# One order for all engines over three images, gray made in place, and new counts of spare products in a two-layer ViT tower

## The chip, the cores and the metric

One core of a Trainium2 chip runs the kernel. The metric is the device time of one execution in microseconds. Engines are named as in the profile: PE (TensorE products), PEld (its weight loads), DVE (VectorE), ACT (ScalarE), POOL (GpSimd) and SP (SyncE, which here only issues DMAs).

## What is computed

Eight images of 3x256x256 go through a tower of depth two. The rows of an edge image are the tokens: 256 tokens of width 256 per image, 16 heads of width 16.

```python
gray = einsum('bchw,c->bhw', x, (0.2989, 0.587, 0.114))
h = abs(scharr(gray)).sum(axis=1) / 2                 # (8, 256, 256)
h = h + proj(softmax(q k^T / 4) v)                    # of layernorm(h), 16 heads
h = h + einsum('bsi,oi->bso', layernorm(h), ternary(w) * scale)
f = lambda d: exp(d @ proj_mat.T * d.shape[-1]**-0.25 - max + 1e-4)   # 64 features
h = h + proj(f(q) (f(k)^T v) / (f(q) sum f(k)))       # of layernorm(h)
h = h + gated_ffn_int8(layernorm(h))                  # one scale over all tokens
```

The last line needs the largest magnitude over all tokens of all images, so it starts when every image has passed the rest.

## The kernel before

`per_image_layers` (lines 152 to 1413) does everything but the last line for one image after the other; `gated_feed_forward` (from 1416) is the last line. In `per_image_layers` each engine has its own hand-written function `step(i)`: a list of calls whose image is `i` plus or minus an offset, so one step of an engine holds work of several images. `run_steps(engine, step, behind, ahead)` (line 85) unrolls the first and last steps and puts the middle ones in a loop. `present(i)` tells which offsets exist. The order in a step is the order on the engine; semaphores alone tie the engines together.

Work on one image, with the lines that the prediction's steps touch:

- **Gray and edges.** ACT scales the red plane (`gray_red`, 901), DVE adds green and blue (`gray`, 627) and leaves the result in `gpad`; SP writes it to DRAM and reads it back in strips (`write_padded`, `read_columns`); PE convolves (`conv`, line 1096), ACT takes magnitudes and DVE adds the two maps (`tokens`, line 647).
- **Layer norm** at four sites: statistics on DVE (659, 663), rstd on POOL (536, 538), the application on DVE (669, `norm_apply`).
- **Queries and keys.** PE multiplies (1120), ACT adds the bias (931). Each float is split in three bf16 parts, the high one by ACT (937), the others by DVE (`split_high`, `split_middle`, `split_low`, 690 to 699). SP stacks six products' parts above one another, six DMAs for queries and six for keys per layer (`stack0` 385, `stack1` 390), each part when it is ready.
- **Softmax attention (layer 0).** `row_scores` (1163) puts four heads of 128 tokens into one of two PSUM buffers `score[0]`, `score[1]`; DVE takes their row maxima (`score_max`, 719), eight groups per image. The maxima are split, turned by PE (1145), copied by ACT (941, tile `mt`) and appended to the query stack by a DMA of SP (418). `column_scores` (1194) then gives the shifted scores in the same two buffers, ACT takes the exponent (`softmax_exp`, 948), PE multiplies by the values (`attend`, 1177), turns the heads (1206), DVE divides (`normalise`, 749 to 755), PE turns and projects (1078, 1128) and DVE adds the residual (`residual`, 763).
- **Ternary layer.** One product (1128, weights `wtern`) and DVE's `ternary_residual` (769).
- **Linear attention (layer 1).** `features` (1225) uses the two score buffers a third time: DVE takes the queries' maxima (`query_max`, 727), then for keys the maximum (732) and `kp` (734) out of the buffer. `query_features` (1237) uses them a fourth time, read by ACT (957, `qp`). `key_values` (1256) and `linear_heads` (1277) are products in other banks.

`PLACE` says which of the two spare PSUM banks (`bank[0]`, `bank[1]`), or `heads_out` (4), each small product takes. A buffer is refilled by PE when its last reader has counted its semaphore: `Buffer.fill` keeps who that was.

```python
    def fill(self, pe, i, reader, per, count, lag):
        if self.note:
            s, p, k, ago = self.note
            pe.wait_ge(s, (i - ago) * p + k)
        self.note = (reader, per, count, lag)
        return self.tensor
```

For the last image alone, `keep_busy(dst, n)` (1066) puts `n` spare products of an identity before some steps of PE; their results are never read. In the first images' time the int8 weights of the last layer are rounded on DVE (`round_weights(0..2)`, 601: gate, up, down), turned by PE (`turn_weights`) and the small and ternary weights made ready (`weights`, 775).

## Time and profile before

| what | us |
|---|---|
| median of 3 runs | 528.72 (525.76 to 528.86) |
| the profiled execution's own time | 528.75 |
| its span in the trace | 526.9 |
| PE busy, share of the span | 449.6 (85%) |
| PEld busy | 300.3 (57%) |
| DVE busy | 397.5 (75%) |
| ACT busy | 250.2 (47%) |
| POOL busy | 72.2 (14%) |
| mean granted clock of PE | 0.955 |

A row of the trace names the line, the engine and the operation, then what is written and read (`score<-ks,qs`), the tile's shape, and in brackets how long the engine had stood idle and which engine's result ended it. A granted clock of 1.00 is 2.4 GHz, one of 0.5 is 1.2 GHz.

### The profile page before, as it was taken

The page shows a single profiled execution, that of the slowest core. Times are in us where ns is not written, and L with a number is a line of the kernel's source. Part 1 is how long each engine was busy: PE and PEld are TensorE (multiplying, and loading weights), DVE is VectorE, ACT ScalarE, POOL GpSimd, SP SyncE. Part 2 cuts the span into 40 slices and gives each one's busy share as a digit, 9 for nine tenths or more (in the row PEclk, how much of TensorE's full clock was granted, in tenths as well). Part 3 has the DMA queues.
Part 4 walks back from the last instruction along what each step waited for, and adds up shares of the span by engine and source line. Part 5 has one row for each costly group of instructions (what it writes and reads, how often), then busy time and mean ns, then how long its engine had stood idle before and what let it go on. Part 6 is the DMA issues. An engine that isn't in the chain of part 4 may idle for free. (4 is left out here: it accounts for less than half of the span.)

```text
span 526.9 us, 10466 instructions
## 1 busy us (share of the span) xinstructions
PE 449.6 (85%) x3977; PEld 300.3 (57%) x3981; DVE 397.5 (75%) x777; ACT 250.2 (47%) x345; POOL 72.2 (14%) x119
## 2 busy tenths in 40 slices
PE   5887797789899979979997997999898787878785
PEld 1453364557566757756774775677575464433344
DVE  1357495875888899789889978878977547389977
ACT  1120462266347436634843673384355432248683
POOL 6000101010102010210201021020201101013300
PEclk9996797899799999989999998999999998999999
DMA  3749418137305812740581272044022022000004
GB/s 110 183 136 271 155 43 162 61 97 183 110 1 143 198 49 77 178 132 0 141 193 52 74 177 76 0 124 120 4 71 54 1 64 60 1 0 1 0 21 140
DMA packets 52004, 48.27 MB, mean 92 GB/s; under 512 B 6402, under 2 KB 51204, under 8 KB 51972
## 3 DMA queue, kind: packets, MB, share of 16 engines
q1 hardware_dynamic: 51918, 47.79, 34.6%
q8 instruction: 21, 0.34, 0.3%
q14 instruction: 11, 0.09, 0.1%
q10 hardware_dynamic: 54, 0.05, 0.0%
HBM read 18.03 MB, written 4.21 MB: 42 GB/s over the span
## 5 line engine op out<-in xcount | busy, mean ns | idle before, releaser
L719 DVE TENSOR_REDUCE negm<-score 128x4 f32<-128x1024 f32 x64 | 75.9, 1219 | 15.8 <-PE score L1163 15.2
L948 ACT ACTIVATE pt<-score 128x1024 f32<-128x1024 f32 x64 | 61.9, 1022 | 14.3 <-PE score L1194 13.0
L1120 PE MATMUL bank<-xt,wqkv 128*128 128x256 f32 x256 | 62.8, 395 | 1.6 <-ACT xt L919 1.6
L1163 PE MATMUL score<-ks,qs 96*128 96x256 bf16 x256 | 42.0, 302 | 20.9 <-DVE kp L734 11.5
L1120 PEld LDWEIGHTS bank<-xt,wqkv 128*128 128x128 f32 x256 | 48.1, 195 | 14.7 <-issue 7.7
L547 POOL TENSOR_TENSOR hb<-h,bproj 128x512 f32<-128x512 f32 x16 | 20.9, 1305 | 215.3 <-DVE h L763 131.0
L1163 PEld LDWEIGHTS score<-ks,qs 96*128 96x128 bf16 x256 | 23.8, 106 | 36.8 <-DVE kp L734 13.2
L1194 PE MATMUL score<-qs,ks 99*128 99x256 bf16 x256 | 36.9, 284 | 7.0 <-DMA qs<-mt 5.6
L931 ACT ACTIVATE qkf<-bank,bqk 128x256 f32<-128x256 f32 x64 | 26.7, 468 | 31.2 <-PE bank L1120 31.0
L953 ACT ACTIVATE kp<-kp,small 128x1024 f32<-128x1024 f32 x16 | 18.4, 1150 | 41.3 <-DVE kp L734 41.3
L1128 PE MATMUL bank<-wproj,at 128*128 128x256 f32 x128 | 32.8, 401 | 4.5 <-ACT at L990 4.5
L1194 PEld LDWEIGHTS score<-qs,ks 99*128 99x128 bf16 x256 | 23.3, 100 | 21.5 <-issue 9.6
L1177 PE MATMUL heads_out<-pt,va 128*32 128x256 f32 x512 | 35.1, 393 | 0.0
L727 DVE TENSOR_REDUCE negm<-score 128x16 f32<-128x1024 f32 x16 | 18.9, 1220 | 20.6 <-PE score L1225 20.6
L536 POOL TENSOR_TENSOR vare<-mv,small 128x2 f32<-128x2 f32 x32 | 8.1, 253 | 175.1 <-DVE mv L663 175.1
L1128 PE MATMUL bank<-wqkv,xt 128*128 128x256 f32 x128 | 30.4, 380 | 0.5 <-ACT mt L941 0.5
L1128 PEld LDWEIGHTS bank<-wproj,at 128*128 128x128 f32 x128 | 24.1, 198 | 8.8 <-ACT at L990 5.9
L919 ACT ACTIVATE xt<-bank 128x512 f32<-128x512 f32 x24 | 14.3, 597 | 31.0 <-PE bank L1078 31.0
L911 ACT ACTIVATE columns<-heads_out 128x1024 f32<-128x1024 f32 x8 | 8.1, 1011 | 40.8 <-PE heads_out L1096 40.8
L957 ACT ACTIVATE qp<-score,small 128x1024 f32<-128x1024 f32 x16 | 17.0, 1110 | 22.1 <-PE score L1237 21.9
L1128 PEld LDWEIGHTS bank<-wqkv,xt 128*128 128x128 f32 x128 | 23.1, 190 | 3.2 <-ACT mt L941 0.6
L538 POOL TENSOR_TENSOR rstd<-vare,small 128x2 f32<-128x2 f32 x32 | 24.2, 755 | 2.5
(171 smaller groups left out, 853.2 us busy)
## 6 DMA issues: line engine op xcount, KB each, us to landing
qks<-parts SPq DMA_DIRECT2D x96, 128.0 KB, 2.4
xin<-in_x SPq DMA_DIRECT2D x8, 768.0 KB, 5.3
columns<-padded_gray SPq DMA_DIRECT2D x24, 256.0 KB
qs<-parts SPq DMA_DIRECT2D x48, 128.0 KB, 2.9
ks<-parts SPq DMA_DIRECT2D x48, 128.0 KB, 2.6
padded_gray<-gpad SPq DMA_DIRECT2D x8, 258.0 KB, 2.7
out_h<-hall SPq DMA_DIRECT2D x8, 256.0 KB, 2.1
wqkv<-in_L_attn_w_qkv SPq DMA_DIRECT2D x1, 768.0 KB, 6.8
```

Of the source, the lines that this page charges most:

```text
L538: g.tensor_tensor(rstd[k][:], vare[k][:], small[:, 2:4], ALU.pow).then_inc(rstd_done[k], 1)
L547: g.tensor_tensor(hb[L][:], h[2 * L][:], bproj[L][:].unsqueeze(1).to_broadcast([P, T, D]), ALU.add).then_inc(hb_done[L], 1)
L719: v.tensor_reduce(negm[0][:, t, n:n + 4], score[g % 2][:, :, :].rearrange("p a (b s) -> p (a b) s", b=2), AX.X, ALU.max, negate=True).then ...
L727: v.tensor_reduce(negm[1][:, t, :], feats[t], AX.X, ALU.max, negate=True).then_inc(smax[1], 1)
L931: a.activation(qkf[L][:, j, :], place(f"{'qk'[qk]}{L}")[:, c * S:(c + 1) * S], ACT.Identity, bias=bqk[L][:, j:j + 1], scale=0.25 if qk == ...
L948: a.activation(pt[:, g % 4].rearrange("p h t s -> p h (t s)"), score[g % 2][:, :, :], ACT.Exp).then_inc(exp_done, 1)
L953: a.activation(kp[:, g, :], kp[:, g, :], ACT.Exp, bias=small[:, 4:5]).then_inc(kexp, 1)
L1120: last = mm(dst[:, c * S:(c + 1) * S], wqkv[L][:, kc, col:col + P], xt[:, kc, :], start=(kc == 0), stop=(kc == KC - 1))
L1128: last = mm(dst[:, t * D:(t + 1) * D], lhs[:, kc, t * P:(t + 1) * P], w[:, kc, :], start=(kc == 0), stop=(kc == KC - 1))
L1163: last = mm(dst[:, j // 2, (j % 2) * S:(j % 2 + 1) * S], qs0[0:STACK, n, t * P:(t + 1) * P], ks0[0:STACK, n, :], start=True, stop=True)
L1177: last = mm(o_slots[VW * j:VW * (j + 1), r, :], va[0][:, kt, 4 * r + j, :], pt[:, g % 4, j % 2, kt, :], start=(kt == 0), stop=(kt == T - 1))
L1194: last = mm(dst[:, j, kt * S:(kt + 1) * S], ks0[0:AUG, n, kt * P:(kt + 1) * P], qs0[0:AUG, n, :], start=True, stop=True)
```

## The change

**The order.** Every engine's `step` is written anew, and the work of one image now lies over more steps: PE has steps 0 to 3 behind the image instead of -1 to 2, DVE -1 to 3 instead of -2 to 2, ACT 0 to 4, POOL 0 to 5, SP -2 to 2 instead of -4 to 0. `PLACE` is assigned anew. Row scores are issued one at a time with other products between, features between the column scores. On DVE, `round_weights(1)` stands behind the first feature place of the step (nothing of features exists then) and `round_weights(2)` behind `normalise(0, 0)` and the splits; `weights()` stands behind the splits of image 0. On SP, `load_x(2)` is issued ahead of image 0's stacks. The second image's convolution goes between its predecessor's sixth and seventh row scores.

**Gray in place.** `gray_r`, which was the tile `ao`, is gone; red is scaled within `xin`.

**Waits.** ACT's `high_parts` of layer 0 waits for all column scores of the image before; ACT's `gray_red` no longer waits for gray; `round_weights(2)` waits for the constants.

**Spare products of the last image** change their number: before the row scores 16 to 0, the maxima of layer 1 3 to 0, key values 14 to 3, and the rest as in the diff.

```diff
-PLACE = {"edges": 4, "turn0": 1, "q0": 1, "k0": 0, "v0": 1, "max0": 0, "heads0": 0,
...
+PLACE = {"edges": 4, "turn0": 1, "q0": 1, "k0": 1, "v0": 1, "max0": 1, "heads0": 1, "proj0": 0, "turn1": 1,
...
             def step(i):
                 here = present(i)
...
+                if here[1] and here[2] and not first(i + 1):
+                    load_x(i + 2)
+                if here[0]:
+                    stack_part(i, 0, 0, 0)
+                    stack_part(i, 0, 0, 1)
+                if here[-2]:
+                    send_max(i - 2, 1)
...
-            run_steps(nc.sync, step, 0, 4)
+            run_steps(nc.sync, step, 2, 2)
...
                 if k == 2:
+                    dve.wait_ge(consts, N_CONST)
...
-                v.scalar_tensor_tensor(gray_r[:], xin[:, 2:4, :], GRAY[1], gray_r[:], ALU.mult,
+                v.scalar_tensor_tensor(xin[:, 0:2, :], xin[:, 2:4, :], GRAY[1], xin[:, 0:2, :], ALU.mult,
...
+                if here[-1] and first(i - 1):
+                    round_weights(2)
+                if here[-3]:
+                    norm_stats(i - 3, 3)
                 if here[-1]:
                     residual(i - 1, 0)
+                if here[0] and first(i):
+                    weights()
+                if here[-1]:
+                    norm_stats(i - 1, 1)
                 if here[0]:
                     values(i, 0)
...
-            run_steps(nc.vector, step, 2, 2)
...
+            run_steps(nc.vector, step, 3, 1)
...
-                if later(b):
-                    act.wait_ge(gray_done, b * 2)
-                a.activation(gray_r[:], xin[:, 0:2, :], ACT.Copy, scale=GRAY[0]).then_inc(gray_red_done, 1)
+                a.activation(xin[:, 0:2, :], xin[:, 0:2, :], ACT.Copy, scale=GRAY[0]).then_inc(gray_red_done, 1)
...
                 act.wait_ge(qk_f32[L], b * 4 + piece(L, k).stop)
+                if L == 0 and later(b):
+                    act.wait_ge(st_ps, b * GROUPS)
...
+            def conv_second(i, k):
+                for o in range(2):
+                    conv(i, k + 1, o)
...
-                if last_image(i + k) and site == 1:
-                    keep_busy(dst[:, :], 14)
+                if last_image(i + k) and site > 0:
+                    keep_busy(dst[:, :], (5, 8)[site - 1])
...
-                        if last_image(b):
-                            keep_busy(dst[:, 0, :], 16)
...
-                    keep_busy(place("heads1"), 4)
+                    keep_busy(place("heads1"), 3)
...
+                    if last_image(b):
+                        keep_busy(dst[:, 0, :], 2)
...
-                        keep_busy(dst[:, 0, :], 4)
+                        keep_busy(dst[:, 0, :], 8)
...
-                    keep_busy(dst[:, :], 14)
+                    keep_busy(dst[:, :], 3)
...
-                    keep_busy(heads_out[:, 0, :], 4)
+                    keep_busy(heads_out[:, 0, :], 2)
...
-                    keep_busy(dst[:, :], 5)
+                    keep_busy(dst[:, :], 4)
...
-                    keep_busy(bank[0][:, :], 16)
+                    keep_busy(score[0][:, 0, :], 16)
...
-            run_steps(nc.tensor, step, 2, 1)
+            run_steps(nc.tensor, step, 3, 0)
```

In the order below, a row is one group of equal instructions: line, operation, what is written and read (a number behind a tile is its buffer), shape and count. The lines of the changed kernel are its own, some 15 to 45 higher.

PE before, from the end of one image's attention to the next image's row scores (`L1194` column scores, `L1177` attend, `L1225` features, `L1163` row scores):

```order
L1194 MATMUL score0<-qs0,ks0 128x256 x4
L1194 MATMUL score1<-qs0,ks0 128x256 x4
L1177 MATMUL heads_out<-pt,va0 32x256 x8
L1120 MATMUL bank1<-xt,wqkv0 128x256 x4
L1225 MATMUL score0<-pms,qks1 128x64 x16
L1225 MATMUL score1<-pms,qks1 128x64 x16
L1177 MATMUL heads_out<-pt,va0 32x256 x8
L1120 MATMUL bank0<-xt,wqkv0 128x256 x4
L1206 MATMUL heads_out<-ident,outt 128x128 x8
L1128 MATMUL bank1<-wqkv0,xt 128x256 x4
L1225 MATMUL score0<-pms,qks1 128x64 x16
L1145 MATMUL bank0<-identb,mpart1 128x128 x2
```

PE now, the same place (`L1238` column scores, `L1221` attend, `L1271` features):

```order
L1238 MATMUL score0<-qs0,ks0 128x256 x4
L1117 MATMUL bank1<-ident,xn_tokens 128x128 x4
L1238 MATMUL score1<-qs0,ks0 128x256 x4
L1271 MATMUL score0<-pms,qks1 128x64 x16
L1221 MATMUL heads_out<-pt,va0 32x256 x8
L1271 MATMUL score1<-pms,qks1 128x64 x16
L1238 MATMUL score0<-qs0,ks0 128x256 x4
L1168 MATMUL bank1<-xt,wqkv0 128x256 x4
L1271 MATMUL score0<-pms,qks1 128x64 x16
L1238 MATMUL score1<-qs0,ks0 128x256 x4
L1191 MATMUL bank0<-identb,mpart1 128x128 x2
L1221 MATMUL heads_out<-pt,va0 32x256 x16
```

The features stood together behind the last column scores; now each stands between two column scores or attends, and each takes over a buffer that ACT's exp has just read.

PE before, at the place where `kp` is read out and the row scores begin:

```order
L1225 MATMUL score1<-pms,qks1 128x64 x16
L1128 MATMUL bank0<-wproj0,at 128x256 x4
L1096 MATMUL heads_out<-columns,wconv 32x256 x16
L1163 MATMUL score0<-ks0,qs0 128x256 x4
L1163 MATMUL score1<-ks0,qs0 128x256 x4
L1078 MATMUL bank0<-ident,xn 128x128 x4
L1256 MATMUL bank1<-kp,va1 32x64 x32
L1163 MATMUL score0<-ks0,qs0 128x256 x4
L1163 MATMUL score1<-ks0,qs0 128x256 x4
```

PE now, from the last features to the row scores (`L1271` features, `L1250` turned heads, `L1283` query features, `L1207` row scores):

```order
L1271 MATMUL score1<-pms,qks1 128x64 x16
L1168 MATMUL bank1<-xt,wqkv0 128x256 x4
L1250 MATMUL heads_out<-ident,outt 128x128 x8
L1117 MATMUL bank1<-ident,ao 128x128 x4
L1283 MATMUL score0<-qks1,pms 64x256 x8
L1176 MATMUL bank0<-wproj0,at 128x256 x4
L1176 MATMUL bank1<-wqkv0,xt 128x256 x4
L1302 MATMUL bank0<-kp,va1 32x64 x32
L1207 MATMUL score0<-ks0,qs0 128x256 x4
L1117 MATMUL bank1<-ident,xn 128x128 x4
L1207 MATMUL score1<-ks0,qs0 128x256 x4
L1207 MATMUL score0<-ks0,qs0 128x256 x4
```

Two groups stood between the second key features and the first row scores, which came in pairs; now seven groups stand between, and other products stand between the row scores.

DVE before, in the fill, behind gray of image 2 (`L611` to `L624` `round_weights(2)`, `L690` to `L699` splits, `L749` and `L755` `normalise(0, 0)`):

```order
L637 SCALAR_TENSOR_TENSOR gpad<-xin,ao 128x2x256
L611 TENSOR_REDUCE ffn_dscale<-xall 128x2
L613 TENSOR_SCALAR ffn_dscale<-ffn_dscale 128x2
L615 RECIPROCAL ffn_winv<-ffn_dscale 128x2
L618 TENSOR_SCALAR xall<-xall,ffn_winv 128x704 x2
L621 TENSOR_SCALAR xall<-xall 128x1408
L624 TENSOR_SCALAR xall<-ident,ffn_dscale 128x128 x2
L690 TENSOR_TENSOR qkf0<-qkf0,parts0 128x512
L695 CAST parts0<-qkf0 128x512
L699 TENSOR_TENSOR parts0<-qkf0,parts0 128x512
L749 RECIPROCAL rec0<-heads_out 128x32
L755 TENSOR_TENSOR ao<-heads_out,rec0 128x512
```

DVE now, behind the first splits of image 1's queries (`L766` and `L772` `normalise(0, 0)`, `L707` to `L716` splits, `L627` to `L641` `round_weights(2)`, `L780` the residual):

```order
L766 RECIPROCAL rec0<-heads_out 128x32
L772 TENSOR_TENSOR ao<-heads_out,rec0 128x512
L707 TENSOR_TENSOR qkf0<-qkf0,parts0 128x512
L712 CAST parts0<-qkf0 128x512
L716 TENSOR_TENSOR parts0<-qkf0,parts0 128x512
L627 TENSOR_REDUCE ffn_dscale<-xall 128x2
L629 TENSOR_SCALAR ffn_dscale<-ffn_dscale 128x2
L631 RECIPROCAL ffn_winv<-ffn_dscale 128x2
L634 TENSOR_SCALAR xall<-xall,ffn_winv 128x704 x2
L637 TENSOR_SCALAR xall<-xall 128x1408
L641 TENSOR_SCALAR xall<-ident,ffn_dscale 128x128 x2
L780 TENSOR_TENSOR h1<-bank0,hb0 128x512
```

The rounding of the third weight stood ahead of the normalisation and now stands behind it and the splits.

## Rows read from the trace of the kernel before

**Rows 1.** Busy time by stage: length, PE, PEld, DVE, ACT, POOL, PE clock, DMA share, GB/s.
```profile
40.96:93.19 52.23, 42.67 (x301) 24.15 (x300) 35.75 (x72) 18.44 (x24) 4.39 (x6) 0.77 0.62 154
...
187.93:233.51 45.58, 41.70 (x435) 30.38 (x434) 40.34 (x81) 25.10 (x37) 6.99 (x10) 1.00 0.44 112
233.51:280.45 46.94, 42.89 (x436) 31.60 (x434) 40.38 (x82) 25.20 (x37) 6.99 (x10) 0.96 0.42 108
...
372.95:463.73 90.78, 76.07 (x773) 51.02 (x772) 57.35 (x121) 36.03 (x49) 7.85 (x14) 0.98 0.14 37
463.73:526.90 63.17, 48.22 (x280) 25.26 (x284) 54.37 (x84) 42.46 (x49) 10.19 (x8) 1.00 0.10 34
```

**Rows 2.** Waits of DVE, 187.93 to 233.51 (total us, times, longest).
```profile
DVE negm L727 <- PE score L1225: 1.9, 1, 1.9
DVE xall L669 <- POOL rstd L538: 0.7, 1, 0.7
DVE h L763 <- PE bank L1128: 0.4, 1, 0.4
DVE negm L719 <- PE score L1163: 0.4, 1, 0.4
DVE h L647 <- issue: 0.3, 1, 0.3
DVE kvd L744 <- PE bank L1264: 0.2, 1, 0.2
```

**Rows 3.** Waits of PE, same stretch.
```profile
PE score L1163 <- DVE kp L734: 2.4, 1, 2.4
```

**Rows 4.** Timeline of PE (start, us, operation, idle before and its releaser).
```profile
233.01 0.61 PE L1163 MATMUL score<-ks,qs 96*128 96x256 bf16 x4 [2.36 <-DVE kp L734]
```

**Rows 5.** Busy time by stage, behind that wait.
```profile
234.20:237.70 3.50, 3.50 (x74) 2.85 (x73) 2.14 (x3) 1.72 (x3) 0.00 (x0) 0.52 0.00 0
```

**Rows 6.** Timeline of SP, stacks of image 0 (start, us of issue).
```profile
29.74 4.84 SPq L385 DMA_DIRECT2D qs<-parts  x6
34.63 3.84 SPq L385 DMA_DIRECT2D ks<-parts  x6
```

**Rows 7.** Busy time by stage, weights' loads.
```profile
40.00:60.00 20.00, 14.59 (x83) 6.32 (x83) 11.85 (x18) 1.40 (x2) 1.33 (x2) 0.74 1.01 276
```

**Rows 8.** DMA issues on the page (KB each, us to landing).
```profile
xin<-in_x SPq DMA_DIRECT2D x8, 768.0 KB, 5.3
```

**Rows 9.** Timeline of PE in the fill.
```profile
60.45 1.87 PE L1194 MATMUL score<-qs,ks 99*128 99x256 bf16 x8 [3.59 <-DMA qs<-mt]
...
75.75 1.04 PE L1206 MATMUL heads_out<-ident,outt 128*128 128x128 f32 x8
...
81.52 1.09 PE L1078 MATMUL bank<-ident,ao 128*128 128x128 f32 x4 [3.01 <-DVE ao L755]
83.34 3.75 PE L1128 MATMUL bank<-wproj,at 128*128 128x256 f32 x8 [0.73 <-ACT at L990]
87.03 2.08 PE L1096 MATMUL heads_out<-columns,wconv 102*32 102x256 f32 x32
```

**Rows 10.** Timeline of DVE in the fill.
```profile
74.14 1.61 DVE L611 TENSOR_REDUCE ffn_dscale<-xall 128x2 f32<-128x1408 f32 x1
...
78.12 0.47 DVE L624 TENSOR_SCALAR xall<-ident,ffn_dscale 128x128 f32<-128x128 f32 x2
...
80.30 0.35 DVE L749 RECIPROCAL rec<-heads_out 128x32 f32<-128x32 f32 x1
```

**Rows 11.** Timeline of DVE in the drain.
```profile
409.53 0.69 DVE L763 TENSOR_TENSOR h<-bank,hb 128x512 f32<-128x512 f32 x1 [1.24 <-PE bank L1128]
```

**Rows 12.** Costliest groups on the page (busy, mean ns, idle before).
```profile
L948 ACT ACTIVATE pt<-score 128x1024 f32<-128x1024 f32 x64 | 61.9, 1022 | 14.3 <-PE score L1194 13.0
...
L727 DVE TENSOR_REDUCE negm<-score 128x16 f32<-128x1024 f32 x16 | 18.9, 1220 | 20.6 <-PE score L1225 20.6
```

**Rows 13.** Timeline of PE, one feature product.
```profile
223.63 0.63 PE L1225 MATMUL score<-pms,qks 96*128 96x64 bf16 x16
```

More of the change, by code:

```diff
@@ L85, in run_steps @@
 def run_steps(engine, step, behind, ahead):
+    if behind + 1 >= IMG - ahead:
+        for i in range(-ahead, IMG + behind):
+            step(i)
+        return
     for i in range(-ahead, behind + 1):
@@ L98, in first, with second @@
     return isinstance(b, int) and b == 0
-def last_step_but(n, i):
-    return isinstance(i, int) and i == IMG + 1 - n
+def second(b):
+    return isinstance(b, int) and b == 1
 class Buffer:
@@ new lines, in step @@
+                if here[0] and first(i):
+                    load_x(1)
+                if here[-2]:
+                    stack_part(i - 2, 1, 0, 1)
+                    stack_part(i - 2, 1, 0, 2)
+                    stack_part(i - 2, 1, 1, 0)
+                if here[-1] and first(i - 1):
+                    stack_projection()
+                if here[-2]:
+                    stack_part(i - 2, 1, 1, 1)
+                if here[0] and first(i):
+                    early_weights()
+                if here[1]:
+                    write_padded(i + 1)
@@ L837, in step @@
                 if here[0]:
-                    score_max(i, (5, 6, 7))
+                    score_max(i, (5,))
+                    score_max(i, (6,))
+                if here[-2]:
+                    key_values(i - 2)
+                if here[0]:
+                    score_max(i, (7,))
                     split_max(i, 0)
+                if here[1] and first(i + 1):
+                    scale_key_bias()
+                if here[-3]:
+                    norm_apply(i - 3, 3)
                 if here[1]:
@@ L855, in step @@
-                if here[-1]:
-                    split_high(i - 1, 1, 1)
-                    split_middle(i - 1, 1, 1)
-                    split_low(i - 1, 1, 1)
-                if here[-2] and not last_step_but(1, i):
-                    residual(i - 2, 1)
-                    norm_stats(i - 2, 3)
-                if here[2]:
-                    gray(i + 2)
-                if here[-2] and not last_step_but(1, i):
-                    norm_apply(i - 2, 3)
-                    largest(i - 2)
@@ L1028, in step @@
+                if here[-1] and first(i - 1):
+                    clip_exponents()
+                if here[-3]:
+                    key_exp(i - 3, 0)
+                if here[-2]:
+                    heads_turned(i - 2, 0)
+                if here[-3]:
+                    key_exp(i - 3, 1)
+                if here[-2] and first(i - 2):
                     turned_weights()
-                if here[-1]:
-                    turned(i - 1, 1)
+                if here[-3]:
+                    query_exp(i - 3, 0)
```

420 lines of the change are left out of this document (220 added, 200 removed).

## Prediction, made before the changed kernel ran

> **What bounds the kernel now.** I read the busy time by stage first. The stages are cut at the start of each image's first row maximum on DVE (line 719), so the distance between two cuts is what one image costs. The reader should see three regimes in [rows 1]: a fill (40.96 to 93.19, 52.23 us for one image), six steps from 93.19 to 372.95 (279.76 us, 46.63 each on average), and a drain of 90.78 us. The last stretch, from 463.73 on, is the gated layer, whose code the change leaves alone; I cost it at nothing. In an even step (187.93 to 233.51, 45.58 us) PE is busy for 41.70 and DVE for 40.34, ACT for 25.10. Two engines are nearly full and neither is quite full, so the step is set by how they wait for each other.
>
> Second, the waits of one even step, engine by engine. DVE loses 1.9 us at its first feature maximum, waiting for PE, and 0.7 us for POOL's rstd; the other four are 0.4 or less [rows 2]. All six sum to 3.9, so DVE needs 45.58 - 3.9 = 41.7 us for its own work with its gaps. PE loses 2.4 us to DVE's kp, in one place [rows 3]. The two waits belong together: PE holds its feature products back until DVE reaches them, then a row score finds the buffer that kp still reads.
>
> Third, the PE row at that place and the clock behind it. At 233.01 PE resumes after 2.36 us [rows 4], and in the 3.5 us that follow the granted clock is 0.52, which is the lower level of 1.2 GHz [rows 5]. That half clock falls into the next step, and the odd steps are just 46.94 - 45.58 = 1.36 us longer, at a mean clock of 0.96 against 1.00 [rows 1].
>
> **The change, part by part.** *The steady step.* No arithmetic is added or taken out, so busy times stay; what can go is waiting. DVE: the four feature maxima and the kp additions now stand before and among the splits of layer 0, and PE issues the feature products between the column scores, while DVE works on layer 1's splits and on gray. The 1.9 us wait goes. The next claim there is `key_max(i-2, 0)`: its product stands behind the seventh exp on the same buffer, so some wait can stay, and I keep all the small ones of [rows 2] for it. Of the rstd wait of 0.7 I leave 0.4, the size of those: `norm_apply(i-3, 3)` now stands some dozens of instructions behind its statistics, but `norm_apply(i-1, 1)` has only `values(i, 0)` between. Sum for an even step: 45.58 - 1.9 - 0.3 = 43.4. PE: between the last key features and the next row score now stand seven groups of products (turned heads, projection, value product and others) where two stood, several us against the 2.4 us that DVE needs for a maximum and a kp piece, so the 2.36 goes: 45.58 - 2.36 = 43.2. The two engines' sums agree, and I take the later one, 43.4. The half clock came behind the 2.36 us wait [rows 4, 5]; without the wait I expect most of the 1.36 us of the odd steps to go too, and leave 0.2 per step. That gives **43.6 us** a step, 3.03 less than 46.63. Bounds: not under 41.7, what DVE needs; above, an order whose waits replace the old ones stays at 46.63 (a worse one is the slower rival).
>
> What is late next: on PE the column scores behind the maxima's DMA row and, on SP, the stacks. SP issues six pieces in 3.84 us [rows 6]; 24 pieces per image are some 16 us of issue in a step of 43, spread out now, so I cost them at nothing; if the last key piece is late the step stays near the old one, which is a rival.
>
> *The fill.* Four edits. (a) The splits of image 0 stand before `weights()`: the query pieces took 4.84 us to issue against 3.84 for the key pieces [rows 6], because the first split came late; 1.0 us goes. (b) `load_x(2)`, 768 KB, is issued ahead of image 0's stacks, while the queue has room, instead of at the head of the weights. The DMA engines are full from 40 to 60 at 276 GB/s [rows 7], so the 768 KB [rows 8] are 2.8 us of that stretch: the row of maxima for which PE waits 3.59 us [rows 9] lands 2.8 us sooner. (c) `round_weights(2)` runs on DVE from 74.14 to 78.5 [rows 10], in front of `normalise(0, 0)`, for which PE waits 3.01 us before 81.52 [rows 9]. It is moved behind the normalisation and the splits, where DVE would wait for the projection anyway. The 4.4 us do not come back in full: the heads are turned until 76.8 [rows 9], so the 80.30 of the normalisation [rows 10] can move by 3.5 us. (d) the second image's convolution, 2.08 us at 87.03 [rows 9], moves among the row scores of image 0, but the value product, as many products as the projection, now stands in its place behind the projection. It costs about half of the projection's 3.75 us [rows 9], 1.9, if the clock is back up by then (the fill's mean is 0.77, [rows 1]): a gain of 2.0 - 1.9 = 0.1. From the end of the normalisation PE takes 5.7 us to the end of the projection; DVE's splits and rounding in that time, 1.8 and 4.4, end 0.5 later, which the value product covers. Sum: 1.0 + 2.8 + 3.5 + 0.1 = **7.4 us**. Bounds: if the rounding is still waited for, 3.8; with all of its 4.4, 8.3. I take 7.4 since rows 9 and 10 place each piece.
>
> *The drain.* Until `residual(7, 0)` at 409.53 [rows 11], 36.58 us after the drain begins, the last image runs by the same order; at the steady step's proportion that is 36.58 x 3.03 / 46.63 = **2.4 us**. The 54 us after it are one image's chain alone: each engine waits for the other, no order helps it, 0. The extra products' counts (16 fewer before the row scores, others up or down by 1 to 11) are run while PE waits; 0, if PE stays at the full clock as it does there (0.98 on average, [rows 1]).
>
> *Small ones, at nothing.* Gray in place takes away a wait of ACT, which is busy 25.10 of 45.58 us. The added wait in `high_parts` holds ACT until the column scores of the image before are done; behind it on ACT stand the second split's source and the exps, but ACT has just run the eighth exp, which needs the same scores. The wait on the constants in `round_weights(2)` was long met.
>
> **Sum.** 6 x 3.03 + 7.4 + 2.4 = 28.0. The profiled execution took 528.75 us (span 526.9); 528.75 - 28.0 = **501 us**. The median of the runs shown is 528.72, the same within 0.03.
>
> **The rivals.**
> *PE is no bound.* In [rows 1] PE's weight loads are busy 30.38 of 45.58 us, 67%, while its products show 91%; if the products' time is pipelining and shrinks whenever less waits, DVE alone sets the step at its need, 41.7 us. Then (46.63 - 41.7) x 6 = 29.6, the drain's share 3.9, the fill 7.4: 528.75 - 40.9 = **488**. Against it: DVE had waits of 0.4 and less at four places which no order takes away wholly. The Trainium skill, "Perfetto Trace Analysis", section "Identifying the Most-Contended Engine", says that matmul busy time is no measure of headroom and weight-load busy time is; by that rule PE has a third of the step free. The trace agrees on the 67%; it does not show PE faster at equal work.
>
> *The steady step stays.* The waits named go, others of their size take their place (the last stacked key rows land after PE wants them, or half clock returns in each step): step 46.63, drain unchanged, fill 7.4, **521**. For it: the two engines are at 91 and 88% and any new hand-over between them lands on both.
>
> *Nothing moves.* The fill is bound by the DMA backlog itself (queue full, share 1.01 in [rows 7]) and the step by the sum of PE's work: **528**, within 1%.
>
> *Slower: the score buffers become a chain.* Now column scores (read by ACT's exp, 1022 ns), features (0.63 us on PE) and feature maxima (1220 ns on DVE) [rows 12, 13] alternate on the same two buffers, where before all exps came first. If PE's products wait at each change of reader, all four maxima wait as the first one does now: 4 x 1.9 on DVE instead of one, so 45.58 + 3 x 1.9 = 51.3 less the 0.3 of rstd and without odd-step cost: 51.0. Six steps lose 6 x 4.4 = 26.4, the drain 3.4, the fill still gives 7.4: **551**. It decides from a step of 46.63 + 7.4 / 6.78 = 47.7 us on (6.78 is six steps and the drain's 0.78); against it, the products of other images stand between the changes.
>
> **How the numbers follow.** A measurement of this kernel can tell about 1% from no change. Forecast (501) 0.52; PE no bound (488) 0.12; steady step stays (521) 0.21; nothing moves (528) 0.07; slower (551) 0.08. Under 523.5, faster by over 1%, lie the first three: 0.85. Same 0.07, slower 0.08. The range reaches down to just above DVE's need alone, 490 (a step of 42 us), and up to the steady step that stays, 521; outside are the slower case, the case of no change and a part of the first rival, 0.2 together.
>
> **What would show it.** In the changed profile: steps of 43 to 44 us between the first row maxima of images, all alike; no wait of DVE above 1 us at the feature maxima, none of PE above 1 us at a row score; granted clock 1.00 there; first maximum of image 1 near 86; the normalisation of image 0 before the last rounding. I am wrong if the steps stay at 46 or more, if PE's new waits are for DMA rows of queries and keys, or if the gain comes from the fill alone.

## The result and the profile after

The changed kernel takes 508.12 us (median of 4 runs, 507.81 to 509.96) against 528.79 (4 runs, 525.76 to 529.03): a ratio of 0.9654, 95% interval 0.9609 to 0.970 (the two medians alone give 0.961). The forecast was 501 us with a range of 490 to 521. It gains 20.3 us of span (526.9 to 506.6) where 28.0 were forecast.

The stages of the changed kernel, cut as before at each image's first row maximum and, at the end, at the first DVE instruction of the last layer (length, then busy us and counts of PE, PEld, DVE, ACT, POOL, granted clock, DMA share, GB/s); they answer to [rows 1]:

```profile
40.77:85.91 45.14, 35.94 (x269) 22.25 (x268) 36.60 (x73) 17.63 (x23) 3.15 (x5) 0.89 0.65 172
...
264.30:308.76 44.46, 41.43 (x434) 30.29 (x434) 40.22 (x82) 24.89 (x36) 6.43 (x11) 1.00 0.38 98
...
353.26:443.44 90.18, 74.29 (x691) 49.41 (x691) 59.44 (x125) 34.21 (x48) 10.63 (x17) 0.96 0.14 37
```

The reader should compare lengths. The fill is 45.14 us, and the first row maximum of image 1 has moved from 93.19 to 85.91, 7.3 earlier. The six steps from there to 353.26 take 267.35, 12.4 less than before; they are now all alike (44.44 to 44.78) and at a clock of 1.00. The drain, cut in the same way in both kernels, was 90.8 and is 90.2. So 7.3 + 12.4 + 0.7 make the gain, against 7.4, 18.2 and 2.4 in the forecast: the fill came as forecast, a third of the steps' gain and most of the drain's did not come. The last layer, whose code is the same, took 63.2 in both profiles.

The waits of DVE in one step, 264.30 to 308.76 (total, times, longest; those left out are 0.4 or less), to be held beside [rows 2]:

```profile
DVE negm L744 <- PE score L1271: 1.8, 1, 1.8
DVE xn L686 <- POOL rstd L554: 0.5, 1, 0.5
...
```

And those of PE, beside [rows 3]:

```profile
PE bank L1117 <- DVE xn L686: 1.0, 2, 0.6
PE score L1238 <- DMA qs<-mt: 0.6, 1, 0.6
PE score L1207 <- DVE negm L736: 0.5, 1, 0.5
...
```

PE's wait of 2.4 us for `kp` is gone. DVE's wait for the first feature product is not: 1.8 us where 1.9 stood. Nothing in these lists explains why a step takes 44.5 us and not the 43.6 forecast, since each entry is small or was there before. What explains it, as an experiment below shows, is no wait but a duration. On POOL, the bias addition of layer 0 in one step (start, length):

```profile
271.81 1.27 POOL L563 TENSOR_TENSOR hb<-h,bproj 128x512 f32<-128x512 f32 x1
```

On DVE, the application of the third norm in the same step:

```profile
271.88 1.67 DVE L686 TENSOR_SCALAR xn<-h,mv,rstd 128x256 f32<-128x256 f32 x2
```

The same instruction in the kernel before:

```profile
196.75 0.73 DVE L669 TENSOR_SCALAR xn<-h,mv,rstd 128x256 f32<-128x256 f32 x2
```

The row holds two instructions. They take 1.67 us against 0.73, beginning 0.07 us behind POOL's addition and ending 0.47 behind its end. In the list of groups it hides as a mean (595 ns for one of five); in the waits it doesn't appear, for DVE counts as busy.

The drain has a hole of its own. PE in the last image's row scores:

```profile
358.86 0.63 PE L1283 MATMUL score<-qks,pms 99*64 99x256 bf16 x8 [1.11 <-DVE negm L736]
360.70 1.04 PE L1207 MATMUL score<-ks,qs 96*128 96x256 bf16 x4 [1.21 <-ACT qp L984]
```

and the stages that follow, with the clock in the third column from the end:

```profile
360.00:365.00 5.00, 4.30 (x19) 3.12 (x20) 5.00 (x6) 1.24 (x2) 1.96 (x3) 0.51 0.00 0
365.00:370.00 5.00, 5.00 (x28) 3.35 (x28) 3.83 (x12) 1.59 (x4) 0.00 (x0) 0.81 0.00 0
```

For the other images a convolution stands in those two places. The last image has none, PE waits 1.1 and 1.2 us, and the clock falls to the lower level, 1.2 GHz, from about 360 on.

### The profile page after: what moved, and what is told of

Read it like the earlier page. It is cut to its first block and busy times, and to the rows that moved or that the text cites. A ratio compares the mean times of both kernels' runs of the same rounds, so it can differ in the third digit from the quotient of the medians.

```text
span 506.6 us, 10358 instructions
## 1 busy us (share of the span) xinstructions
PE 432.5 (85%) x3952; PEld 289.3 (57%) x3952; DVE 399.8 (79%) x777; ACT 248.4 (49%) x345; POOL 70.1 (14%) x119
## 5 line engine op out<-in xcount | busy, mean ns | idle before, releaser
L736 DVE TENSOR_REDUCE negm<-score 128x4 f32<-128x1024 f32 x64 | 75.8, 1213 | 6.0 <-PE score L1207 5.5
L975 ACT ACTIVATE pt<-score 128x1024 f32<-128x1024 f32 x64 | 63.7, 1024 | 24.0 <-PE score L1238 22.9
L1168 PEld LDWEIGHTS bank<-xt,wqkv 128*128 128x128 f32 x256 | 46.9, 193 | 10.1 <-ACT xt L944 2.4
L1207 PE MATMUL score<-ks,qs 96*128 96x256 bf16 x256 | 39.6, 281 | 9.8 <-DVE negm L736 6.5
L1238 PE MATMUL score<-qs,ks 99*128 99x256 bf16 x256 | 36.9, 277 | 7.8 <-DMA qs<-mt 7.0
L1207 PEld LDWEIGHTS score<-ks,qs 96*128 96x128 bf16 x256 | 22.3, 99 | 25.1 <-DVE negm L736 11.5
L1221 PE MATMUL heads_out<-pt,va 128*32 128x256 f32 x512 | 34.9, 391 | 0.4 <-ACT pt L975 0.4
L1238 PEld LDWEIGHTS score<-qs,ks 99*128 99x128 bf16 x256 | 22.7, 98 | 18.1 <-issue 6.0
L707 DVE TENSOR_TENSOR qkf<-qkf,parts 128x512 f32<-128x512 f32 x32 | 22.0, 686 | 10.1 <-ACT parts L964 10.1
L1271 PEld LDWEIGHTS score<-pms,qks 96*128 96x128 bf16 x512 | 17.2, 98 | 13.5 <-issue 5.9
L1779 PE MATMUL gu<-xqT,ffn_wt 128*128 (+1 forms) x96 | 22.4, 380 | 1.8 <-DVE hid L1687 1.3
L686 DVE TENSOR_SCALAR xn<-h,mv,rstd 128x256 f32<-128x256 f32 x32 | 19.2, 641 | 5.7 <-POOL rstd L554 5.7
```

The lines of the kernel that those rows point to most:

```text
L686: v.tensor_scalar(dst, tokens_of(b, k, t), mv[k][:, t, 0:1], rstd[k][:, t:t + 1], ALU.subtract, ALU.mult).then_inc(ln_done[k], 1)
L707: v.tensor_tensor(qkf[L][:, piece(L, k)], qkf[L][:, piece(L, k)], parts[L][:, 0, piece(L, k)], ALU.subtract).then_inc(rest[L], 1)
L736: v.tensor_reduce(negm[0][:, t, n:n + 4], score[g % 2][:, :, :].rearrange("p a (b s) -> p (a b) s", b=2), AX.X, ALU.max, negate=True).then ...
L975: a.activation(pt[:, g % 4].rearrange("p h t s -> p h (t s)"), score[g % 2][:, :, :], ACT.Exp).then_inc(exp_done, 1)
L1168: last = mm(dst[:, c * S:(c + 1) * S], wqkv[L][:, kc, col:col + P], xt[:, kc, :], start=(kc == 0), stop=(kc == KC - 1))
L1207: last = mm(dst[:, j // 2, (j % 2) * S:(j % 2 + 1) * S], qs0[0:STACK, n, t * P:(t + 1) * P], ks0[0:STACK, n, :], start=True, stop=True)
```

## The experiments

All are edits of the changed kernel. Steps are read from the profiled run, between the first row maxima of neighbouring images. A time without a range is that of a single run. The times of one kernel vary by 2 us and more, by more than some of the effects, so the stages decide.

**Where does an added microsecond count?** My first theory after the result was a loop through DVE: split row maxima, their DMA row, five column scores with their exps, the first feature product, and DVE's work from there back to the row maxima. DVE's 1.8 us wait would then be slack. Two kernels put one more reduction on DVE, in two places:

```diff
                     split_low(i - 2, 1, 1)
+                    idle_work()
                     query_max(i - 2, 0)
```

where `idle_work` reduces a 128x1024 view of the identity into a tile that nobody reads.

> The changed kernel with one more reduction of 128x1024 elements on DVE (about 1.2 us, result never read) per image, just ahead of the first feature maximum, where DVE waited 1.8 us. Loop theory (a step is the loop from the split row maxima over their DMA row, five column scores and exps, the first feature product, and DVE's work back to the row maxima): DVE has slack there, so the wait falls from 1.8 to about 0.6, the step stays at 44.5 (within 0.2) and the time at 508 (507 to 510). Rival, DVE's work alone sets the step: each step 1.2 longer, 516 to 518. Rival, PE's work alone sets the step: 508 too.

```profile
263.24:307.54 44.30, 41.43 (x434) 30.30 (x434) 41.35 (x82) 24.83 (x36) 6.41 (x11) 1.00 0.37 98
```

```profile
DVE negm L748 <- PE score L1276: 0.6, 1, 0.6
```

The step is 44.30, no longer than without it, and the wait shrank from 1.8 to 0.6 by the 1.2 us added. The whole run took 510.97: the drain, into which two of the reductions fall, took 92.8 us against 90.2, at a clock of 0.94 against 0.96, and the last layer 64.6 against 63.2, at 0.97 against 1.00. How much of this is the reductions and how much the clock was not separated. The same call ahead of the first row maximum:

> The same extra reduction, 1.2 us per image, but ahead of the first row maximum, in the stretch between the feature maxima and the split row maxima. Loop theory: DVE is on the loop there, so every step grows by about 1.2, from 44.5 to 45.7, and the time by 8 to 10 to 516 to 518, with the wait at the feature maximum unchanged at 1.8. Rival, PE's work alone sets the step: 508 to 510. Rival, DVE's work alone: 516 to 518.

```profile
223.57:269.03 45.46, 41.43 (x435) 30.30 (x434) 41.26 (x82) 24.87 (x37) 6.42 (x11) 1.00 0.44 116
```

Here the step grows to 45.46, by 1.0 of the 1.2. (The time, 518.01, holds more: three of this run's six steps took 46.4 to 47.6 at a clock of 0.93 to 0.96.) So DVE sets the time at the row maxima and not at the feature maxima. This fits the loop, and it rules out that DVE's sum sets the step.

**Does moving DVE's work into the wait help?** If the loop went through DVE at the feature maxima, work moved from behind them into the wait would shorten it.

```diff
+                    values(i - 2, 1)
                     query_max(i - 2, 0)
...
-                    values(i - 2, 1)
                     query_max(i - 2, 1)
```

> The changed kernel with one call moved on DVE: the values of layer 1 (0.6 us) go from behind the first feature maximum to in front of it, into the wait of 1.8 us; their product on PE ends 4 us earlier. Loop theory: 0.6 us leaves the loop, the wait shrinks to 1.2, step 44.5 to 43.9, time 508 to 504 (503 to 505). Rivals, DVE's sum or PE's sum sets the step: no change, 507 to 509.

```profile
265.39:309.81 44.42, 41.43 (x434) 30.30 (x434) 40.31 (x82) 24.87 (x36) 6.40 (x11) 1.00 0.38 97
```

```profile
DVE negm L744 <- PE score L1271: 1.5, 2, 1.2
```

The first wait shrank by the 0.6 us moved, and the step stayed at 44.4; 510.97 us (509.54 to 512.97), no faster. My loop was wrong in this piece: from the features on it doesn't go through DVE. The second kernel moves the last norm's statistics too:

```diff
+                if here[-4]:
+                    norm_stats(i - 4, 3)
...
-                if here[-3]:
-                    norm_stats(i - 3, 3)
```

> As values_in_gap, and the last layer norm's statistics of the image before (1.1 us with their gaps on DVE), from behind the splits of layer 0 into the same wait, one step later; rstd, the application and the largest value follow one step later too. Loop theory: 1.7 us in all leaves the loop, the wait at the feature maximum nearly vanishes, step 44.5 to about 42.9 if PE lets it; PE's products and small waits then become the bound, so I expect 43.2 and a time of 499 (497 to 502); the drain may lose 1 of it. Rival, PE's work is the bound already: 506 to 509.

```profile
266.19:311.56 45.37, 41.43 (x434) 30.30 (x434) 41.22 (x82) 24.89 (x36) 6.39 (x10) 1.00 0.38 97
```

It became slower: 517.64 us (517.52 to 523.69), steps of 45.4. The reason was the best hint of the study. The last norm's rstd follows its statistics and leaves its place on POOL ahead of the other bias addition:

```diff
+                if here[-6]:
+                    rstd_of(i - 6, 3)
                 if here[-3]:
                     rstd_of(i - 3, 1)
-                if here[-5]:
-                    rstd_of(i - 5, 3)
                 if here[-4]:
                     add_bias(i - 4, 1, h2_done)
```

So that addition starts at once,

```profile
309.90 1.26 POOL L563 TENSOR_TENSOR hb<-h,bproj 128x512 f32<-128x512 f32 x1
```

and the second application of the norm on DVE is beside it,

```profile
309.98 1.66 DVE L686 TENSOR_SCALAR xn<-h,mv,rstd 128x256 f32<-128x256 f32 x2 [0.50 <-POOL rstd L554]
```

at 1.66 instead of 0.73, besides that of the third norm. There are two collisions in a step instead of one, and the step is 0.9 longer than with one, 1.8 longer than with none (below).

**The collision alone.** One call moved on POOL:

```diff
-                if here[-3]:
-                    add_bias(i - 3, 0, h0_done)
...
+                if here[-2]:
+                    add_bias(i - 2, 0, h0_done)
                 if here[-3]:
                     rstd_of(i - 3, 2)
```

> The changed kernel with one call moved on POOL: the bias addition of layer 0 (1.26 us, it reads and writes the on-chip memory) runs ahead of the rstd of the third norm instead of behind it, so that it lies beside DVE's row maxima and no longer beside the third application of the norm on DVE. In every step of the changed kernel that application took 1.67 us instead of 0.73, with the addition running at its side. Collision theory: the application is back at 0.73, each step loses 0.9 (44.5 to 43.6), time 508 to 502 (501 to 503). Rival, PE's work sets the step and the slow application is hidden: no change, 507 to 509.

```profile
129.99:175.23 45.24, 42.70 (x434) 31.41 (x434) 38.19 (x77) 24.88 (x36) 3.63 (x8) 0.96 0.40 106
262.41:305.96 43.55, 41.25 (x434) 30.35 (x434) 39.27 (x82) 24.89 (x36) 6.40 (x11) 1.00 0.40 100
```

```profile
269.99 0.74 DVE L686 TENSOR_SCALAR xn<-h,mv,rstd 128x256 f32<-128x256 f32 x2
```

```profile
DVE negm L744 <- PE score L1271: 1.9, 1, 1.9
```

The application takes 0.74 again, and the last four steps are 43.5 to 43.7, shorter by 0.9 to 1.1 each, with DVE's wait at the features still at 1.9. That shows the collision and its price. The time fell less than expected: 506.22 us (504.71 to 508.28), ratio to the kernel before 0.9625 (0.9571 to 0.9679), an interval that overlaps with the changed kernel's. The first two steps did not gain. In the first, both additions now run back to back beside the second application (127.39 to 129.92), and each holds one of its two instructions; the changed kernel has two collisions in that step as well (at 93.6 and 128.8), and both kernels take 44.4 to 44.5 for it. In the next, from 129.99, the collision is gone, but it took 45.24 at a clock of 0.96; PE had just waited 2.0 us for the held application. Whether that wait brought the clock down is not shown: other kernels had the lower clock in that step behind shorter waits.

**Which engine between the column scores and the projection?** Four spare products on PE per image, in two places: ahead of the turn of the linear heads, and ahead of the third turn of tokens, among the row scores.

```diff
                 if last_image(i + k) and L == 1:
                     keep_busy(dst[:, :], 4)
+                elif L == 1:
+                    keep_busy(dst[:, :], 4)
```

> The changed kernel with 4 spare products on PE (0.9 us) per image ahead of the turn of the linear attention's heads, between the column scores and the projection of the softmax attention. Theory of two stretches (PE sets the time from the first column score to that projection; DVE sets it from there through the row maxima): each step 0.9 longer, 44.5 to 45.4, time 508 to 514 (513 to 516). Rival, DVE alone sets the step: 508 to 510.

```profile
267.48:312.80 45.32, 42.29 (x438) 30.69 (x438) 40.34 (x81) 24.89 (x36) 6.42 (x11) 1.00 0.37 94
```

> The same 4 spare products (0.9 us) per image, but ahead of the third turn of tokens, among the row scores, where PE waits 0.6 us for DVE's application and 0.5 for a row maximum. Theory of two stretches: DVE leads there, so at most 0.3 per step, 508 to 510. Rival, the sum of PE's work sets the step: 513 to 516 as for the other place.

```profile
264.23:308.69 44.46, 42.07 (x438) 30.72 (x438) 40.19 (x81) 24.86 (x36) 6.40 (x11) 1.00 0.38 97
360.00:365.00 5.00, 3.99 (x27) 3.05 (x28) 4.99 (x6) 1.13 (x2) 1.92 (x2) 1.00 0.00 0
```

(The second row is a stretch of its drain, spoken of below.) PE was 0.9 and 0.6 us busier. In the stretch the step grew to 45.32 (514.25 us), among the row scores it stayed at 44.46 (506.56 us). So a step is two stretches: PE sets the time from the column scores to the projection, DVE from the projection through the norm and the row maxima, and each has slack in the other's stretch. (Each engine was tried at one place in either stretch; where exactly one stretch gives way to the other was not tried.) DVE's 1.8 us lies in PE's stretch and is worth nothing; PE's waits of 1.0 and 0.5 lie in DVE's.

**The hole in the drain.**

```diff
                     conv_ahead(i, 0, 0)
+                elif here[-1]:
+                    keep_busy(place("edges")[:, 0, :], 4)
```

and the same behind the second half of the convolution.

> The changed kernel with 4 spare products in each of the two places among the last image's row scores where a convolution stands for the other images and nothing for the last. There PE waited 1.1 and 1.2 us and then ran at a granted clock of 0.51 from 360 to 365 and 0.81 from 365 to 370. If those waits bring the clock down: clock 1.00 there, the drain 2 us shorter (89.8 to 87.8), time 506 (505 to 507). If the lower clock is hidden behind DVE or has another cause: no change, 508.

```profile
353.66:442.18 88.52, 73.37 (x699) 48.19 (x699) 59.33 (x125) 34.19 (x48) 10.61 (x17) 1.00 0.14 38
360.00:365.00 5.00, 3.66 (x25) 2.35 (x24) 5.00 (x7) 1.65 (x2) 2.13 (x3) 1.00 0.00 0
```

The clock stays at 1.00 and the drain is 88.52 against 90.18, 1.7 shorter. The time, 507.12, doesn't show it, since another step of this run (129.16 to 175.83) took 46.67 at a clock of 0.96. So the half clock is on the path and costs about 1.7. What brings it down is less clear: the kernel with spare products among the row scores kept both waits in its drain (1.11 and 1.21 us), had 4 spare products only behind them and more work on PE in the step before, and its clock stayed at 1.00 too (its second row above, and 88.5 us from 353.15 to 441.63). So the two waits alone don't bring it down, and the cause stays open; the drain of 88.5 in this kernel too supports the 1.7.

**The spare counts.** The old numbers in the new order (16 ahead of the row scores, 14 ahead of the second turn of tokens, 14 ahead of the key values, and the others):

```diff
+                        if last_image(b):
+                            keep_busy(dst[:, 0, :], 16)
...
-                    keep_busy(dst[:, :], (5, 8)[site - 1])
+                    keep_busy(dst[:, :], 14)
```

> The changed kernel with the last image's spare products at the numbers of the kernel before (16 ahead of its first row scores, 14 ahead of the second turn of tokens, 14 ahead of the key values and so on). I costed the new numbers at nothing. By the trace after, the old ones would stand on the path in the new order: 16 products are 3.6 us ahead of row scores for which PE has no wait there, 14 against 5 add 2.1 less a wait of 0.6, 14 against 3 add 2.5: the last step and the drain 5 to 7 longer together, 513 to 515. If they run in waits: 508.

```profile
352.61:449.12 96.51, 79.28 (x704) 52.01 (x704) 59.35 (x125) 34.22 (x48) 10.63 (x17) 0.93 0.13 34
```

515.60 us; the drain is 96.51, 6.3 longer, as expected, at a clock of 0.93 against 0.96. (The last layer took 64.7 here, 1.5 more.) The new counts belong to the new order. The drain is also 5.7 longer than the 90.8 of the kernel before, whose clock was 0.98: with the old numbers the new order made the drain longer, not shorter.

**The terms of the fill.** The third rounding back behind the second:

```diff
                     round_weights(1)
+                    round_weights(2)
...
-                    round_weights(2)
```

> The changed kernel with the third weight's rounding (4.4 us on DVE) back ahead of the first image's normalisation, behind the second rounding. Now DVE waits 1.5 us for the turned heads before that normalisation. My term (the rounding ahead delays the normalisation): first row maximum of image 1 from 85.9 to 88.8, 2.9 later, time 511 (510 to 512). Rival, the fill's length is set by PE and the DMA row: within 0.5 of 85.9, 508.

```profile
40.97:89.51 48.54, 37.00 (x269) 22.91 (x268) 36.62 (x73) 17.67 (x23) 3.09 (x5) 0.86 0.59 160
```

```profile
77.86 1.09 PE L1116 MATMUL bank<-ident,ao 128*128 128x128 f32 x4 [3.62 <-DVE ao L772]
```

The fill is 48.54, 3.4 longer, and PE waits 3.62 for the normalisation instead of 1.27, 2.4 longer. In all other kernels made from the changed one this wait is 1.26 or 1.27, so the 2.4 are the rounding's. The other 1.0 came with a lower clock (0.86 against 0.89), and fills scatter: in the ten kernels whose edits were not made for it, it took 42.6 to 45.2. So the term is there, between 2.4 and my 3.5. The time of 516.05 holds more than that: a step of 46.65 at a clock of 0.96, a drain 0.9 and a last layer 1.5 longer. The image load behind the stacks:

```diff
+                    load_x(2)
                     rest_of_weights()
...
-                if here[1] and here[2] and not first(i + 1):
+                if here[1] and here[2] and not first(i + 1) and not first(i):
                     load_x(i + 2)
```

> The changed kernel with the load of image 2 back at the head of the weights' loads, behind image 0's stacks. My term said that 768 KB at 276 GB/s is 2.8 us of a full queue and that the first image's column scores wait for its end: column scores from 58.2 to 61.0, first row maximum of image 1 2.8 later, 511. Since the loads now end at 54, before the row of maxima is issued at 55.1, I now expect that only what passes 55 counts: 1 to 2 us later, 509 to 510.

```profile
60.66 1.03 PE L1239 MATMUL score<-qs,ks 99*128 99x256 bf16 x8 [2.81 <-DMA qs<-mt]
```

The column scores wait 2.81 us for the row of maxima instead of 1.17, 1.6 longer. They start at 60.66 instead of 58.23, but 0.9 of these 2.4 us stood already at the first row maximum of image 0, whose stacks this edit can only bring earlier: it came at 41.65 in this run and at 40.77 in the other, and lies between 40.5 and 42.6 over all the kernels of this study. From that maximum to the column scores it is 19.0 against 17.5, 1.5 longer. That lies in the 1 to 2 that I expected here, not at the forecast's 2.8. (514.41 us; the next step, the drain and the last layer were 1.4, 1.0 and 1.5 longer.)

**The two gains together.**

> The two edits that gave something, together: the bias addition of layer 0 ahead of the third rstd on POOL, and 4 spare products in each of the two empty places of the last image. By the stages measured for each: steps 43.5 from the third image on (0.93 less in five steps, 4.6), the drain 1.7 less: 508.1 to about 502 (500 to 506). If the two share their gain, 504 to 506.

```profile
307.03:350.59 43.56, 41.26 (x434) 30.34 (x434) 38.06 (x79) 24.35 (x35) 6.38 (x11) 1.00 0.32 81
350.59:439.78 89.19, 74.84 (x699) 49.20 (x699) 58.41 (x125) 34.18 (x48) 10.58 (x17) 0.98 0.14 37
```

505.27 us (median of 6, 502.45 to 507.79), ratio to the kernel before 0.9599 (0.955 to 0.9647). Steps of 43.6 and a drain 1.0 shorter are there; the sum of 502 is not, mostly because the step of image 2 took 45.25 at a clock of 0.96 where 43.5 was expected. Just ahead of it stand both additions on POOL in one piece, and the norm application beside them:

```profile
127.93 2.53 POOL L563 TENSOR_TENSOR hb<-h,bproj 128x512 f32<-128x512 f32 x2
```

```profile
128.00 2.61 DVE L686 TENSOR_SCALAR xn<-h,mv,rstd 128x256 f32<-128x256 f32 x2 [0.50 <-POOL rstd L554]
```

It is the fastest median of the study, 2.9 us under the changed kernel's, but the kernel before, run beside it, was 2.7 faster too (526.14 against 528.79), and the intervals of the two ratios overlap. So its advantage is shown by the stages and not by the times.

## Why the prediction was right, and where it was not

**The fill, 7.4 forecast, 7.3 measured.** The largest piece was right and the three others were not; that the sum agrees within 0.1 is luck. In the trace after, on PE (beside [rows 9]):

```profile
28.91 1.99 PE L1168 MATMUL bank<-xt,wqkv 128*128 128x256 f32 x8 [1.01 <-ACT qkf L956]
...
45.99 3.59 PE L1135 MATMUL heads_out<-columns,wconv 102*32 102x256 f32 x32
...
58.23 1.03 PE L1238 MATMUL score<-qs,ks 99*128 99x256 bf16 x8 [1.17 <-DMA qs<-mt]
...
75.20 0.63 PE L1117 MATMUL bank<-ident,ao 128*128 128x128 f32 x4 [1.27 <-DVE ao L772]
```

and on DVE (beside [rows 10]):

```profile
50.16 2.35 DVE L736 TENSOR_REDUCE negm<-score 128x4 f32<-128x1024 f32 x2 [2.51 <-PE score L1207]
...
73.97 0.36 DVE L766 RECIPROCAL rec<-heads_out 128x32 f32<-128x32 f32 x1 [1.53 <-PE heads_out L1250]
...
76.76 1.61 DVE L627 TENSOR_REDUCE ffn_dscale<-xall 128x2 f32<-128x1408 f32 x1
```

Cut at the same places in both traces, the 7.3 are: 0.2 to the first row maximum of image 0, 2.0 from there to the column scores, 0.6 from there to the end of the turned heads, 3.5 from there to the turn of the normalised rows, 1.0 from there to the first row maximum of image 1. (a) The splits ahead of `weights()` were to give 1.0; the first maxima moved by 0.2 only (40.96 to 40.77), less than they scatter. The key product at 28.91 now waits 1.01 for ACT, because `PLACE` puts it in the bank of the query product: I had read the bank table and not priced it. (b) 2.8 forecast, 2.0 by the traces, 1.5 to 1.6 by the run that undoes it. (c) 3.5 forecast, 3.5 by the traces, 2.4 to 3.4 by its run; the rounding at 76.76 now lies behind the normalisation at 73.97. (d) 0.1 forecast: from the turn ahead of the projection to the first row maximum it was 11.67 and is 10.71, 1.0 better. The convolution put among the row scores has a price too: it ran 3.59 us at 45.99, and DVE waited 2.51 for the seventh row score (50.16). What the sum did not have is the clock: the fill's mean rose from 0.77 to 0.89, and how much of the 7.3 that gave was not separated. And one profile does not fix the fill to tenths, as the 42.6 to 45.2 of the ten other kernels show. (A slip: the fill's lower bound adds up to 3.9, not 3.8.)

**The steps, 43.6 forecast, 44.5 measured.** The step that failed is the line "No arithmetic is added or taken out, so busy times stay". A DVE instruction became 0.93 us longer, because the order put POOL's bias addition beside it. It did so in each of the six steps, twice in the first. Six times 0.93 is 5.6 of the 5.8 us that the steps fell short. The run without the collision gives back 4.0 of that, in the last four steps, which are then 43.5 to 43.7, the forecast within 0.1; in the first two it gains nothing, so for them the cause is not shown. The trace of before has both calls and both durations, and it has a collision of its own, which the prediction did not see:

```profile
210.51 1.28 POOL L547 TENSOR_TENSOR hb<-h,bproj 128x512 f32<-128x512 f32 x1 [5.11 <-DVE hall L763]
211.40 0.94 DVE L634 SCALAR_TENSOR_TENSOR ao<-xin,ao 128x512 f32<-128x512 f32 x1
212.47 1.15 POOL L538 TENSOR_TENSOR rstd<-vare,small 128x2 f32<-128x2 f32 x1
```

The first instruction of gray took 0.94 to 0.98 beside a bias addition of POOL, in every step from 139.86 to 326.01, where it takes 0.68 to 0.69 in the earlier ones and in the changed kernel (at 241.24). Behind it POOL's rstd took 1.15 instead of 0.70 beside gray's second instruction, and the 0.7 that DVE then waited for that rstd is the 0.7 of [rows 2]. The new order took this collision away and made a larger one.

The agreement at 43.5 is partly luck. "The 1.9 us wait goes" was wrong: five exps, the DMA row and the value product stand ahead of the first feature product, and the wait stayed at 1.8. It didn't matter, since it lies in PE's stretch. In its place DVE's own time fell: 43.55 less 3.3 of waits is 40.25, where I had kept 41.7. One reason can be read in the changed kernel's rows:

```profile
284.19 0.68 DVE L707 TENSOR_TENSOR qkf<-qkf,parts 128x512 f32<-128x512 f32 x1
284.79 0.73 DVE L686 TENSOR_SCALAR xn_tokens<-h,mv,rstd 128x256 f32<-128x256 f32 x2
...
296.22 0.68 DVE L707 TENSOR_TENSOR qkf<-qkf,parts 128x512 f32<-128x512 f32 x1
296.94 0.43 DVE L712 CAST parts<-qkf 128x512 bf16<-128x512 f32 x1
```

A split behind other work starts 0.08 before the one ahead has ended; a split directly behind the split it needs (296.22, 296.94) starts 0.04 after. The new order has fewer such pairs. Added up over one step of the kernel before and one of the run without the collision, the 1.5 us by which DVE's own time fell are 0.7 of more overlap between neighbours, 0.3 to 0.4 of fewer short gaps, and 0.4 of shorter instructions, 0.26 of it in gray, whose collision is gone. No run tried these apart.

The 2.36 us wait for `kp` went, the rstd wait became 0.5 (0.4 forecast), and the half clock of the odd steps went with PE's wait: all steps of this profile run at 1.00. In ten of the twelve kernels made from it, though, at least one of the first two steps still has 0.93 to 0.96.

**The drain, 2.4 forecast, 0.7 measured.** Both terms failed, the 2.4 for the order and the nothing for the spare products. The drain cut at `residual(7, 0)`, in the kernel before and then in the changed one:

```profile
372.95:409.53 36.58, 33.12 (x367) 23.82 (x366) 28.22 (x55) 19.93 (x27) 3.02 (x5) 1.00 0.17 46
409.53:463.73 54.20, 42.96 (x406) 27.20 (x406) 29.13 (x67) 16.10 (x22) 4.83 (x9) 0.97 0.12 31
```

```profile
353.26:394.22 40.96, 35.44 (x306) 24.97 (x306) 31.15 (x56) 20.22 (x27) 3.67 (x5) 0.92 0.15 41
394.22:443.44 49.22, 38.85 (x385) 24.44 (x385) 28.29 (x69) 13.98 (x21) 6.96 (x12) 1.00 0.13 34
```

The part that was to be 2.4 shorter is 4.4 longer, and the chain behind it, in which nothing was to change, is 5.0 shorter. Of the 4.4, about 1.7 are the half clock at 360 to 370, by the run without it; the rest is still there in that run (39.3 us to the residual). "If PE stays at the full clock" did not hold. And the spare products were not free: with their old numbers the chain behind the residual took 55.0 instead of 49.2 (at a clock of 0.94 instead of 1.00). That the gain falls short of the forecast by just these 1.7 is a coincidence: with the old numbers in the new order the drain grew by 5.7, and the new numbers took 6.3 back.

**The rivals.** "PE is no bound" falls: 0.9 us of products in PE's stretch made the step 0.8 longer. The Trainium skill, "Perfetto Trace Analysis", "Identifying the Most-Contended Engine", judges PE's headroom by the share of peak FLOPs and by weight-load busy time, not by matmul busy time. Weight loads were busy for 67% of a step here, and the third that this leaves was not free: in PE's stretch the added work cost nearly its full length. "Slower" had one of its four waits (1.8 at the first feature product), in a place where it costs nothing. "The steady step stays" and "nothing moves" were not seen.

## What to carry to other kernels

A list of waits tells who was late, not whether it mattered: an extra microsecond put into the wait, and into another place, tells which engine sets the time in which stretch. When an order is laid out anew, look at durations as well as waits, for each engine pair that can hold each other up; a mean over five instructions hides one that doubled. When parts of a forecast sum to the measured total, cut both traces at the same places and compare the parts: here the fill and the drain each held errors of opposite sign. And spare work that keeps the clock up has to be placed anew with every new order.

## What was not expected of the hardware

POOL's addition (1.27 us, two operands and the result in the on-chip memory) held DVE's norm application up: 1.66 to 1.67 us instead of 0.73 whenever the two met (2.61 beside two additions in a row). The row maxima, which DVE reads from PSUM, did not suffer beside the same addition (1213 ns on average, as before). The Trainium skill, "SBUF — State Buffer", "SBUF: two separate sides", says that DVE, in its 2-port modes or with two inputs in SBUF, and GpSimd share one pair of ports under an exclusive lock and that the loser fully blocks. The trace agrees in kind, and in the kernel before the holding went both ways (gray 0.94, then rstd 1.15). It does not show a full block: the first of the application's two instructions took 1.35 us instead of 0.41 and ended 0.15 behind the addition, where a full block would leave all of its 0.41 behind. POOL's times are rough in this profile, so the 0.15 is uncertain. None of this was priced in the forecast.

Half clock came back in single steps of several runs (46.67 and 46.65 us at 0.96 for the step of image 2) without an edit there, and in the last layer of five (64.6 to 64.7 us at 0.95 to 0.97 where 63.2 at 1.00 stood). What triggers it in one run and not in another stays open.
